# New-key values of all eight kv heads in one row-tiled batch per sequence

## The diff under test

The new values of all eight kv heads of a sequence are added in one batch after the eighth pair, instead of four heads after the fourth pair and four after the eighth. So the sums stay open in the four banks for the whole sequence: the second half of the heads writes columns 128 to 255 of the same banks, with no start flag of its own. Both transposes of packed new probabilities now come together, into the first 256 columns of `pt_ps[0]` instead of a spare corner of the fourth output bank, and ScalarE copies them out as one 128x256 tile. VectorE copies the sums out once per sequence in two parts of two banks each (512 columns per part, as before), one before and one after the reduction of the scores of the fourth pair of the next sequence. The last sequence keeps the two batches of four heads.

```diff
@@ -227,7 +227,7 @@
 
         SPLIT = (SLOTS + 1) // 2 * PSIZE
         scores_ps = s_ps[:, HID - SPLIT:HID - SPLIT + KEYS]
-        new_ps = o_ps[:, PER - 1, P:2 * P]
+        new_ps = pt_ps[0][:, 0:HALVES * P]
 
 
         def sc(name, shape, dt=F32):
@@ -385,6 +385,10 @@
         TURN_TOTALS = FIRST_LATE + 2
         FETCH_AT = (0, 1, 2, 4, 6, 7, 8, 10)
 
+        def last_of_all(t, n):
+
+            return isinstance(t, int) and TB * t + n // HK == NB - 1
+
         def last_sequence(t, n):
 
             return isinstance(t, int) and TB * t + n // HK + 1 >= NB
@@ -672,7 +676,7 @@
                 through = x % HALVES == 0 and (isinstance(t, int) is False or HALVES <= k < HALVES * (NB - 1))
                 if through:
                     pool.wait_ge(s_o, k)
-                    pool.wait_ge(s_pvn, k)
+                    pool.wait_ge(s_pvn, TB * t + x // HALVES)
                 if after_start(k - 1):
                     pool.wait_ge(s_nt, k - 1)
                 late = x * PER - FIRST_LATE
@@ -897,12 +901,15 @@
                     if after_start(p - 3):
                         act.wait_ge(s_pv, p - 3)
                     act.activation(probs_t[:, n % 2], pt_ps[n % 2][:, :], ACT.Copy).then_inc(s_ptc, 1)
-                    if n % PER == 1:
-                        k = TP // PER * t + (n - 2) // PER
-                        act.wait_ge(s_nt, k + 1)
-                        if after_start(k - 1):
-                            act.wait_ge(s_pvn, k - 1)
-                        act.activation(new_t[:, (n - 2) // PER % 2], new_ps, ACT.Copy).then_inc(s_ntc, 1)
+                    b, alone = TB * t + (n - 2) // HK, last_of_all(t, n - 2)
+                    if n % HK == 1 or n % PER == 1 and alone:
+                        f = (n - 2) // PER % HALVES
+                        half = slice(f, f + 1) if alone else slice(0, HALVES)
+                        act.wait_ge(s_nt, TP // PER * t + (n - 2) // PER + 1)
+                        if after_start(b):
+                            act.wait_ge(s_pvn, b)
+                        act.activation(new_t[:, half], new_ps.rearrange("p (f n) -> p f n", f=HALVES)[:, half],
+                                       ACT.Copy).then_inc(s_ntc, 1)
                 if do_split:
                     split_k(t, n + K_AHEAD)
                 if n % HK in Q_SPLITS and not last_sequence(t, n):
@@ -1071,44 +1078,53 @@
                     pe.wait_ge(s_inv, 1)
                 if after_start(p - 1):
                     pe.wait_ge(s_ptc, p - 1)
+                b, alone = TB * ((p - n) // TP) + n // HK, last_of_all((p - n) // TP, n)
+                if n % HK == 0 and after_start(b):
+                    pe.wait_ge(s_ntc, b)
+                elif alone and n % PER == 0:
+                    pe.wait_ge(s_ntc, b + 1)
                 for j in range(NCH):
                     last = pe.transpose(pt_ps[n % 2][:, j * P:(j + 1) * P],
                                         probs[:, n % (2 * PER), j * P:(j + 1) * P], ident)
                 last.then_inc(s_pt, 1)
 
-            def turn_new(k, n):
+            def turn_new(k, p, f):
+
                 pe.wait_ge(s_newp, k + 1)
-                if after_start(k):
-                    pe.wait_ge(s_o, k)
-                pe.transpose(new_ps, new_p[:, n % 2].rearrange("p h s -> p (h s)"), ident)\
+                pe.wait_ge(s_ptc, p)
+                pe.transpose(new_ps[:, f * P:(f + 1) * P], new_p[:, f].rearrange("p h s -> p (h s)"), ident)\
                   .then_inc(s_nt, 1)
 
             def values(p, k, n, arrived):
 
                 f, h = n // PER % UNITS_KEPT, n % PER
+                cols = slice(f % HALVES * P, (f % HALVES + 1) * P)
                 if h == 0:
                     pe.wait_ge(s_v[f], 16 * NCH * arrived)
-                    if after_start(k):
-                        pe.wait_ge(s_o, k)
-                if h == PER - 1:
-                    pe.wait_ge(s_ntc, k + 1)
+                if h % 2 == 0 and f % HALVES == 0 and after_start(k):
+                    pe.wait_ge(s_o, k - 1 + h // 2)
+                if h == 0 and isinstance(k, int) and k == GROUPS - 1:
+                    pe.wait_ge(s_o, k)
                 pe.wait_ge(s_ptc, p + 1)
                 for j in range(NCH):
-                    last = pe.matmul(o_ps[:, h, 0:P], vt[:, f, j, h * D:(h + 1) * D],
-                                     probs_t[:, n % 2, j * P:(j + 1) * P], start=(j == 0), stop=False)
+                    last = pe.matmul(o_ps[:, h, cols], vt[:, f, j, h * D:(h + 1) * D],
+                                     probs_t[:, n % 2, j * P:(j + 1) * P], start=(j == 0 and f % HALVES == 0),
+                                     stop=False, skip_group_check=True)
                 last.then_inc(s_pv, 1)
 
-            def new_values(n, arrived):
-
-                c, f = n // HALVES % 2, n % HALVES
+            def new_values(b, n, arrived, halves):
+
+                c = n // HALVES % 2
+                pe.wait_ge(s_ntc, b + 1 + (halves[0] if len(halves) == 1 else 0))
                 if isinstance(arrived, int) and arrived == 1:
                     pe.wait_ge(s_vfirst[c], 16)
                 else:
                     pe.wait_ge(s_vnew[c], 16 * (arrived - 1))
-                for h in range(PER):
-                    q = slice(SEQ * h, SEQ * h + SEQ)
-                    last = pe.matmul(o_ps[:, h, 0:P], vn[q, c, f, :], new_t[q, n % 2, :], start=False,
-                                     stop=True)
+                for f in halves:
+                    for h in range(PER):
+                        q = slice(SEQ * h, SEQ * h + SEQ)
+                        last = pe.matmul(o_ps[:, h, f * P:(f + 1) * P], vn[q, c, f, :], new_t[q, f, :], start=False,
+                                         stop=True, skip_group_check=True)
                 last.then_inc(s_pvn, 1)
 
             def slot(t, n, do_scores, do_turn, do_values):
@@ -1117,13 +1133,20 @@
                     scores(t, n)
                 if do_turn:
                     turn_probs(p - 2, n - 2)
-                    if (n - 2) % PER == PER - 1:
-                        turn_new(k + (n - 2) // PER, (n - 2) // PER)
+                    m = (n - 2) // PER
+                    if (n - 2) % PER == PER - 1 and last_of_all(t, n - 2):
+                        turn_new(k + m, p - 2, m % HALVES)
+                    elif (n - 2) % HK == HK - 1:
+                        for f in range(HALVES):
+                            turn_new(k + m - 1 + f, p - 2, f)
                 if do_values:
                     arrived = 2 * t + (n - 3) // (2 * HK) + 1
                     values(p - 3, k + (n - 3) // PER, (n - 3) % TP, arrived)
-                    if (n - 3) % PER == PER - 1:
-                        new_values((n - 3) % TP // PER, arrived)
+                    b, m = TB * t + (n - 3) // HK, (n - 3) % TP // PER
+                    if (n - 3) % PER == PER - 1 and last_of_all(t, n - 3):
+                        new_values(b, m, arrived, (m % HALVES,))
+                    elif (n - 3) % HK == HK - 1:
+                        new_values(b, m, arrived, range(HALVES))
                 if isinstance(t, int) and t == NT - 1 and n == TURN_TOTALS:
                     pe.wait_ge(s_invq, NORMED)
                     for f in range(HALVES):
@@ -1371,20 +1394,31 @@
                 dve.tensor_tensor(q_lo[:, c, cols], q_raw[:, c, cols], q_hi[:, c, cols].bitcast(F32),
                                   ALU.subtract).then_inc(s_qlo, 1)
 
-            def keep_o(t, n):
-
-                k = TP // PER * t + n // PER - 1
-                b, f = (n // PER - 1) // HALVES % 2, (n // PER - 1) % HALVES
-                dve.wait_ge(s_pvn, k + 1)
-                if isinstance(k, int) and k == 0:
-                    for c in range(V_RING):
-                        dve.wait_ge(s_vstored[c], 16 * TB * (UNITS - QK_UNITS) // V_RING)
-                done = 2 * t + (n // PER - 1) // (2 * HALVES)
-                if f == 0 and after_start(done):
-                    dve.wait_ge(s_ostored[b], 16 * done)
-                if isinstance(k, int) and k >= HALVES * NORMED and f == 0:
-                    dve.tensor_copy(o_raw[0][:, k // HALVES], o_ps[:, 0, 0:P]).then_inc(s_o_late, 1)
-                dve.tensor_copy(o_sb[:, b, f * PER:(f + 1) * PER], o_ps[:, :, 0:P]).then_inc(s_o, 1)
+            def keep_o(t, n, part):
+
+                s = TB * t + n // HK - 1
+                b, done = (n // HK - 1) % 2, 2 * t + (n // HK - 1) // 2
+                banks = slice(part * PER // 2, (part + 1) * PER // 2)
+                if part == 0:
+                    dve.wait_ge(s_pvn, s + 1)
+                    if isinstance(s, int) and s == 0:
+                        for c in range(V_RING):
+                            dve.wait_ge(s_vstored[c], 16 * TB * (UNITS - QK_UNITS) // V_RING)
+                    if after_start(done):
+                        dve.wait_ge(s_ostored[b], 16 * done)
+                    if isinstance(s, int) and s >= NORMED:
```

(25 more changed lines are left out.)

## The program it belongs to

```python
q = rope(rmsnorm(x @ Wq.T))            # 32 query heads, D = 128
k = rope(rmsnorm(x @ Wk.T)); v = x @ Wv.T    # 8 kv heads, 32 new tokens per sequence
kc = k_cache[block_table].reshape(bsz, L, HK, D)     # L = 16 pages * 32 = 512
vc = v_cache[block_table].reshape(bsz, L, HK, D)
valid_c = jnp.arange(L)[None, :] < cache_seqlens[:, None]
k_all = jnp.concatenate([kc, k], axis=1); v_all = jnp.concatenate([vc, v], axis=1)
scores = jnp.einsum('bqhd,bkhd->bhqk', q, repeat(k_all)) * SCALE
scores = jnp.where(valid, scores, -1e30)
probs = softmax(scores)
o = jnp.einsum('bhqk,bkhd->bqhd', probs, repeat(v_all))
x = x + o.reshape(bsz, seqlen, HQ * D) @ Wo.T
```

## The kernel as it stood

| what | value |
|---|---|
| device time, median of 3 runs | 1216.79 us (1213.91 to 1217.77) |
| the profiled execution: its time, its span | 1219.19 us, 1217.6 us |
| TensorE busy over the span | 1159.4 us (95%) |
| VectorE, ScalarE, GpSimd busy | 857.2 us (70%), 818.7 us (67%), 727.7 us (60%) |
| cached values, L1097, 2048 matmul records | 270.7 us busy, 275 ns each |
| the chain that ended last: TensorE's share | 84% |
| in that chain: L1097, L1060, L1075 | 18%, 16%, 9% |
| in that chain: L1110, L1083 | 2%, 1% |

### Its profile

The page is one execution under the profiler, slowest core; times in us unless marked ns, Lnnn a source line. Parts: engine busy times, 40 slices in busy tenths (PEclk is TensorE's granted clock), DMA queues, the critical chain, the costliest instruction groups (busy, mean ns, idle before and its releaser), DMA issues.

```text
span 1217.6 us, 27691 instructions
## 1 busy us (share of the span) xinstructions
PE 1159.4 (95%) x7946; PEld 1009.8 (83%) x7946; DVE 857.2 (70%) x1865; ACT 818.7 (67%) x1835; POOL 727.7 (60%) x715
## 2 busy tenths in 40 slices
PE   2889999999989999999999999999999799999998
PEld 0466778888868999999999999999999777777775
DVE  5667888888714777787778778777778655654464
ACT  1366778888826888888888888888888622222320
POOL 0257678888850566676676676676677835543311
PEclk9899999999989999999999999999999999999999
DMA  8999846655594899989899989989895777877001
GB/s 335 405 403 355 323 148 197 178 179 169 170 321 106 279 314 326 333 293 329 296 332 295 330 288 322 303 289 326 300 314 184 247 244 249 283 221 219 5 1 69
DMA packets 216289, 312.95 MB, mean 257 GB/s; under 512 B 20420, under 2 KB 176836, under 8 KB 207108
## 3 DMA queue, kind: packets, MB, share of 16 engines
q1 hardware_dynamic: 189090, 224.34, 55.5%
q0 software_dynamic: 26240, 86.79, 21.0%
q10 hardware_dynamic: 866, 0.79, 0.2%
HBM read 265.57 MB, written 46.27 MB: 256 GB/s over the span
## 4 chain that ended last, share of the span: by engine, by line
PE 84%; DVE 4%; issue 4%; DMA 3%; SPq 2%; ACT 2%; POOL 1%; DVEq 0%; ACTq 0%; POOLq 0%
PE o_ps L1097 18%; PE proj_ps L997 18%; PE s_ps L1060 16%; PE acc L1151 12%; PE pt_ps L1075 9%; PE turn_ps L1009 3%; DMA w_sb<-w 2%; PE o_ps L1110 2%; PE l_ps L985 2%; PE acc L1190 2%; DVE wo_lo L1444 2%; SPq L448 1%; PE acc L1181 1%; PE acc L1205 1%; PE o_ps L1083 1%
## 5 line engine op out<-in xcount | busy, mean ns | idle before, releaser
L629 POOL DMA_INDIRECT vt<-vcache,v_now x256 | 293.4, 1146 | 69.4 <-issue 67.5
L1097 PE MATMUL o_ps<-probs_t,vt 128*128 128x128 f32 x2048 | 270.7, 275 | 1.4 <-issue 1.3
L1407 DVE CUSTOM_DVE_ANT_0 probs<-s_ps,mask 128x544 f32<-128x544 f32 x256 | 184.0, 719 | 110.3 <-issue 109.0
L1097 PEld LDWEIGHTS o_ps<-probs_t,vt 128*128 128x128 f32 x2048 | 248.9, 192 | 2.0 <-issue 2.0
L899 ACT ACTIVATE probs_t<-pt_ps 128x512 f32<-128x512 f32 x256 | 152.2, 594 | 72.6 <-PE pt_ps L1075 72.0
L917 ACT ACTIVATE probs<-probs,low 128x544 f32<-128x544 f32 x256 | 190.5, 744 | 0.7 <-DVE low L1407 0.7
L1362 DVE TENSOR_TENSOR k_lo<-kt,k_hi 128x544 fp32r<-128x544 f32 x256 | 188.4, 736 | 1.5 <-ACT k_hi L856 1.5
L639 POOL TENSOR_TENSOR straight<-straight,crossed 128x512 f32<-128x512 f32 x80 | 117.7, 1471 | 97.0 <-DVE sumsq L1328 96.6
L1060 PE MATMUL s_ps<-k_hi,q_hi 128*128 128x288 f32 (+1 forms) x512 | 169.3, 331 | 2.7 <-DVE low L1407 2.5
L856 ACT ACTIVATE k_hi<-kt 128x544 fp32r<-128x544 f32 x256 | 167.4, 655 | 0.0
L997 PE MATMUL proj_ps<-w_hi,x1t_hi 128*128 128x512 f32 x384 | 159.7, 416 | 8.1 <-ACT square L887 5.6
(11 more groups left out here) (130 smaller groups left out, 2308.6 us busy)
## 6 DMA issues: line engine op xcount, KB each, us to landing
kt<-kcache SPq DMA_DIRECT2D x512, 128.0 KB
w_sb<-w SPq DMA_DIRECT2D x33, 1024.0 KB, 11.0
w_raw<-wqkv SPq DMA_DIRECT2D x22, 1024.0 KB, 5.6
qk_scratch<-staged SPq DMA_DIRECT2D x80, 256.0 KB, 2.8
q_raw<-qk_scratch SPq DMA_DIRECT2D x32, 512.0 KB, 4.8
o_scratch<-o_sb POOLq DMA_DIRECT2D x30, 512.0 KB
inv_b<-inv_scratch SPq DMA_DIRECT2D x8, 1920.0 KB, 15.6
o_raw<-o_scratch SPq DMA_DIRECT2D x7, 2048.0 KB, 11.6
```

The source lines that it names most:

```text
L629: pool.indirect_dma_start(vt[:, k, j], None, vcache.rearrange("r (f n) -> (r f) n", f=HALVES), bass.IndirectOffsetOnAxis(ap=v_now[:, c, f ...
L1097: last = pe.matmul(o_ps[:, h, 0:P], vt[:, f, j, h * D:(h + 1) * D], probs_t[:, n % 2, j * P:(j + 1) * P], start=(j == 0), stop=False)
L1407: dve.tensor_tensor_reduce(probs[:, n % (2 * PER)], scores_ps, mask[:, n // HK % 2], -SCALE, 3e38, ALU.add, ALU.min, low[:, n % 4:n % 4 + 1])\
```

## Timing with the edit

Change in run time: -0.92%.

The kernel after takes 1205.57 us (median of 4 runs, 1202.78 to 1207.3), against 1217.11 us for the kernel before in the same comparison (4 runs). The ratio is 0.9908, 95% interval 0.9882 to 0.9934: 11.5 us less. The profiled spans differ by 1217.6 - 1205.7 = 11.9 us.

The account below looks back on a forecast made before the run. TensorE, busy without a gap, was taken to bound the attention stage. From 1216.8 us, 31 sequences at 0.27 us saved 8.3 us, with copies and evictions adding nothing: 1208.5 us, range 1203.5 to 1214.5.

Parts of the forecast that it names:

- TensorE's own spacing: Attention stage: TensorE, busy 100.00 of 100.00 us at full clock, sets the pace, so the change is worth its effect there.
- one switch between full-array and row-tiled matmuls: TensorE, attention stage: switches to the four-row-tile form are halved, all matmuls kept; 31 sequences give 5.6 to 11.2 us.
- copies and evictions add nothing to the path: VectorE's second 0.69 us eviction fits barely in 0.71 us idle; ScalarE's one wider copy comes before the next transposes.
- The saving per sequence: TensorE's new-value batches: a doubled batch pays 0.18 us once, saving 0.18 to 0.36 us per sequence, taken as 0.27.
- The rival: VectorE: four-block strided eviction takes 1.4 us, holds next scores some 0.5 us per sequence, 1224 us; slower at all: 0.06.
- What was feared: the DMA engines: Attention stage: at a share of 0.95, gathered values arrive too late for a 2% shorter stage; about 1215 us.

## Afterwards

### Why the prediction was right, and which term was too small

**What held.** The prediction was that TensorE's own spacing sets the attention stage, that the change takes away one switch between full-array and row-tiled matmuls in each of 31 sequences, and that copies and evictions add nothing to the path: 8.3 us less, 1208.5 us in a range of 1203.5 to 1214.5. The kernel took 1205.57 us, 11.5 us less (ratio 0.9908, 0.9882 to 0.9934). In a stretch of 100 us in the middle of the attention stage TensorE is busy all 100.00 us before and after, and 25 sequences in a row take 9.79 us less, 0.39 us each.

**The main cause, shown.** The gain is the price of one visit to the row-tiled form per sequence, that is, of going from full-array matmuls to matmuls on 32-row tiles and back. With the batch of eight heads cut in two inside the same slot, and all copies, transposes, evictions and banks as in the changed kernel, the time went back to 1217.88 us, 12.3 us more and level with the kernel before, whose median beside it was 1216.21 us (ratio 1.0013, 0.9999 to 1.0027). The slot grew by 0.40 us, and 31 x 0.40 = 12.4 us.

**The term that was mis-sized.** The saving per sequence was put at 0.18 to 0.36 us and taken as 0.27 us; it is 0.39 us, outside these bounds. The prediction read a batch of four heads as 0.18 us before the first matmul and 0.43 us behind it, and let between 0.25 and 0.43 us of it double with the heads. Only 0.22 us of the batch doubles. In its place the runs show a price by rounds of four row tiles. From the start of the cached values to the next scores, less the 0.81 us of a plain slot:

| the batch | us | 0.37 + 0.22 x rounds |
|---|---|---|
| one matmul | 0.59 | 0.59 |
| four, on four row tiles | 0.61 | 0.59 |
| eight, on four row tiles | 0.83 | 0.81 |
| eight, on one row tile | 2.16 | 2.13 |
| eight, on all 128 rows, no row tiles | 1.78 | |

A round is up to four of these matmuls, each on a tile of its own; eight on one tile are eight rounds. The third column is a fit to the first four rows. A round costs 0.22 us whether one tile works in it or four, and each visit to the row-tiled form costs some 0.37 us besides. The same eight matmuls on the full array had a gap of 0.08 us ahead of them, so about 0.3 us of the 0.37 us goes with the form; what the 0.08 us is stays open. The sum by the right term is 31 x 0.39 = 12.1 us, of which the stage shows 11.0 us and the medians of the whole kernel 11.5 us.

The Trainium skill, TensorEngine Tiling (Array Packing), Tiling Modes, under Key Properties, says that a change of the tiling mode, though not of the tile, drains TensorE, and that different tiles work in parallel. The traces agree: a visit costs about 0.37 us besides the matmuls, which is what a drain would look like, though no trace shows the drain itself; and eight matmuls on four tiles cost 0.83 us, eight on one tile 2.16 us.

**What was feared: the evictions.** The rival was that a strided eviction would take twice as long and hold the next scores. Each half took 0.69 us as before, and the copy before had been strided as well: it read four blocks of 128 columns from four banks. VectorE still sat idle 0.24 us before the reduction that follows. The idle time of 0.71 us had been read as leaving 0.02 us beside a copy of 0.69 us; the copy did fit there.

**What was feared: the DMA engines.** Busy at a share of 0.95, they were said to leave perhaps no room for a shorter stage. With seven of the eight new-value matmuls left out in 31 sequences the kernel went on to 1199.85 us, so they did not set the length of the stage. But they took a little back. In the kernel after, ScalarE waited 1.49 us for a transfer of queries at one place early in the stage, and TensorE lost 0.9 us over two slots; the kernel before has no such wait. With the seven matmuls left out the wait was 2.38 us. The three experiments with a slower stage (the batch cut in two, the full array, one row tile) have no such wait either. That is one trace of each kernel, so it is likely, and not shown, that the faster stage causes this wait.

**What was given back.** The stage itself shrank by 11.0 us, 1.1 us short of 31 x 0.39. The late transfer accounts for 0.9 us. Near the end TensorE waits 1.1 us for GpSimd to pack the new probabilities (0.3 us before) and 1.0 us more in all for VectorE's reductions, but 1.3 us of idle time that the kernel before had there is gone. No run tested these waits one by one.

### What to carry to other kernels

Where TensorE has no idle time, count the switches between array forms as well as the matmuls: here a visit to the row-tiled form cost some 0.37 us, almost as much as two full matmuls of 128 columns (0.21 us each). Collect small row-tiled matmuls into one visit, in full rounds over the tiles, if PSUM can hold the sums open that long and if the larger evictions fit in idle time of the engine that copies them. To price a group of short matmuls, take the distance from the start of the work before it to the start of the work behind it, against the same distance without the group, at two sizes of the group: one size does not tell the fixed part from the part that grows. When the sum of the savings does not come out, compare the two kernels slot by slot: that shows where the rest was lost, while a total of waits of the same size can mislead.

### What the runs showed of the hardware that was not expected

A row-tiled batch with one matmul costs 0.59 us, one with four on four tiles 0.61 us: three of the four were nearly free. Expected had been a quarter of the growing part for each. And with the eight matmuls on the full array, without row tiles, the gap before the batch did not vanish but fell from 0.18 to 0.08 us.
